# Attention over pairs of fields with a small tower: the side turn behind the first half of a set, scaling on ScalarE, four product sets, and a ring of 16 sets for the operand of the sums

## What was changed

- The side turn stands between A(s) and B(s) of its set, and no longer before A(s), on TensorE, ScalarE (where the field copies follow `relu("A", e)`) and in the order of the banks.
- `x` holds four sets of products and no longer three. In the loop VectorE forms products e+3 and e+4, and no longer e+2 and e+3; in an iteration with a side turn the side sums stand between the two, as before.
- The softmax weights are scaled by 1/total on ScalarE (`normalize`) and no longer on VectorE; the factor 100 goes into the tower's first weights.
- The last field's transpose, once a tile, is part of a side turn (`side_last`), and its copy moves from ScalarE to VectorE.
- `diag` is a ring of 16 sets and no longer holds 32; ScalarE fills it in 16 copies of eight sets a tile, and no longer in eight copies of eight or 24.
- In the head, 40 warm-up matmuls become 16 and two times 4 between the first transposes, the index addition is split, ScalarE makes the wrapped copies of all but the first set, and more products are formed ahead.

In the functions not shown, `product` waits for `main_done` of A of set s - X_RING, as before with X_RING as given, and for its `low`.

```diff
-    X_RING, SPLIT_RING, FM_RING = 3, 3, 3
+    X_RING, SPLIT_RING, FM_RING = 4, 3, 3
...
-    WARM_UP = 40
+    WARM_UP, WARM_BETWEEN = 16, 4
+    FIRST_INDEX = 16
+    LAST_TURN = 4
...
-    DIAG_FIRST = 2 * BSETS
-    DIAG_PIECES = 2 * GROUPS
+    DIAG_RING, DIAG_PART = 4 * BSETS, 2 * BSETS
+    DIAG_PIECES = GROUPS * TSETS // DIAG_PART
...
-        diag = sb("diag", [P, TSETS, GROUPS, FIELDS])
+        diag = sb("diag", [P, DIAG_RING, GROUPS, FIELDS])
...
         turns = []
         for s in range(SETS):
+            turns.append(("A", s))
             if s == 2:
                 turns.append(("S", 0))
             if s % BSETS == 0 and s > 0:
                 turns.append(("S", s // BSETS))
-            turns += [("A", s), ("B", s)]
+            turns.append(("B", s))
         turns += [("S", BLOCKS), ("S", BLOCKS + 1)]
         turn_of = {turn: n for n, turn in enumerate(turns)}
...
-        def last_tile(e):
-
-            return e // TSETS + 1 if e % TSETS == 0 and e // TSETS + 1 < TILES else None
+        def side_last(m):
+
+            return m // TBLOCKS + 1 if m % TBLOCKS == LAST_TURN and m // TBLOCKS + 1 < TILES else None
...
-        TOWER_DIAG = 3
+        TOWER_DIAG = (3, 5, 7, 8)
...
+                n, T, at = side_final(m), side_last(m), slot("S", m)
                 if n is not None:
-                    at = slot("S", m)
                     final(n, main_psum[:, at + 1:at + 3, :])
-
-            square = weights[:, 0:FIELDS * WRAPPED].rearrange("p (i j) -> p i j", j=WRAPPED)
+                if T is not None:
+
+                    dve.wait_ge(last_filled, T + 1)
+                    wait(dve, fields_copied, SIDE_COPIES * (TBLOCKS * (T - 1) - 1))
+                    nc.vector.tensor_copy(last_t[:, T % 2, :], main_psum[:, at + 1, 2 * MOVING:2 * MOVING + P]).then_inc(
+                        last_copied, 1)
...
-            def softmax_norm(T):
+            def softmax_scale(T):
 
                 dve.wait_ge(exp_done, T + 1)
-                nc.vector.reciprocal(total[:, 1:2], total[:, 0:1]).then_inc(scale_step, 1)
-                dve.wait_ge(scale_step, 2 * T + 1)
-                nc.vector.tensor_scalar(total[:, 2:3], total[:, 1:2], 100.0, None, ALU.mult).then_inc(scale_step, 1)
-                dve.wait_ge(scale_step, 2 * T + 2)
-                wait(dve, weights_turned, T)
-                scale = total[:, 2:3]
-                low_rows = SHIFTS + 1
-                for to, source in (
-                        (normed[:, 0:low_rows, :], square[:, 0:low_rows, 0:KEPT]),
-                        (normed[:, low_rows:KEPT, SHIFTS:KEPT], square[:, low_rows:KEPT, SHIFTS:KEPT]),
-                        (normed[:, low_rows:FIELDS, 0:SHIFTS], square[:, low_rows:FIELDS, FIELDS:WRAPPED]),
-                        (normed[:, KEPT, SHIFTS:KEPT], square[:, SHIFTS:KEPT, KEPT])):
-                    nc.vector.tensor_scalar(to, source, scale, None, ALU.mult).then_inc(normed_ready, 1)
+                wait(dve, normed_ready, NORM_OPS * T)
+                nc.vector.reciprocal(total[:, 1:2], total[:, 0:1]).then_inc(scale_ready, 1)
...
-            wrap_first(0)
+            wrap_first()
             product(0)
-            wrap_first(1)
             product(1)
-            wrap_first(2)
-            wrap_first(3)
+            product(2)
             for e in range(0, SETS, 2):
                 T, t = e // TSETS, e % TSETS
-                if e + 2 < SETS:
-                    product(e + 2)
-                m = side_before(e)
+                if e + 3 < SETS:
+                    product(e + 3)
+                m = side_within(e)
                 if m is not None:
                     side_sums(m)
-                if e + 3 < SETS:
-                    product(e + 3)
+                if 0 < e < SETS - 4:
+                    product(e + 4)
                 if t == 0 and T >= 1:
                     softmax_max(T - 1)
-                if e + 1 >= WHOLE:
+                if e + 1 >= WHOLE and e > 2:
                     remainder(e + 1)
                 if e + 2 < SETS:
                     remainder(e + 2)
+                if e == 0:
+                    remainder(3)
+                    product(4)
                 if t == 0 and T >= 1:
-                    softmax_norm(T - 1)
+                    softmax_scale(T - 1)
                 if t == 2 and T >= 1:
                     softmax_turn(T - 1)
                 if e == 2 * BSETS:
                     dve.wait_ge(tower_loaded, 80)
                     nc.vector.tensor_tensor(w1[:, 0, :], w1[:, 0, :], w1[:, 2, :], ALU.add).then_inc(w1_summed, 1)
+                    nc.vector.tensor_scalar(w1[:, 1, :], w1[:, 1, :], 100.0, None, ALU.mult).then_inc(w1_summed, 1)
...
-            def copy_last(T, bank):
-                act.wait_ge(last_filled, T + 1)
-                wait(act, fields_copied, SIDE_COPIES * (TBLOCKS * (T - 1) - 1))
-                nc.scalar.activation(last_t[:, T % 2, :], bank, ACT.Copy).then_inc(last_copied, 1)
-
-            def fill_diag(T, g, sets):
+            def fill_diag(T, part, g):
 
                 act.wait_ge(weights_turned, T + 1)
-                wait(act, final_filled, TBLOCKS * T)
-                q = slice(TSETS * g, TSETS * (g + 1))
-                nc.scalar.activation(diag[q, sets, g, :], normed_t[q, sets, :], ACT.Copy).then_inc(diag_ready, 1)
+                wait(act, final_filled, TBLOCKS * T + 2 * (part - 1))
+                q, at = slice(TSETS * g, TSETS * (g + 1)), DIAG_PART * (part % 2)
+                nc.scalar.activation(diag[q, at:at + DIAG_PART, g, :],
+                                     normed_t[q, DIAG_PART * part:DIAG_PART * (part + 1), :], ACT.Copy).then_inc(
+                                         diag_ready, 1)
 
             def diag_pieces(e):
 
-                T, t = e // TSETS - 1, e % TSETS - BSETS
-                if T < 0 or t < 0:
+                T, t = e // TSETS - 1, e % TSETS
+                if T < 0:
                     return
-                if t < BSETS:
-                    for g in (t, t + 1):
-                        fill_diag(T, g, slice(0, DIAG_FIRST))
-                elif t < BSETS + 2 * GROUPS:
-                    fill_diag(T, (t - BSETS) // 2, slice(DIAG_FIRST, TSETS))
+                if BSETS <= t < 2 * BSETS:
+                    for g in (t - BSETS, t - BSETS + 1):
+                        fill_diag(T, 0, g)
+                elif t >= DIAG_PART:
+                    fill_diag(T, t // DIAG_PART, t % DIAG_PART // 2)
...
+            def normalize(T, part):
+                act.wait_ge(scale_ready, T + 1)
+                wait(act, weights_turned, T)
+                to, source = norm_parts[part]
+                nc.scalar.activation(to, source, ACT.Copy, scale=total[:, 1:2]).then_inc(normed_ready, 1)
...
+            for v in range(BSETS - 1):
                 copy_first(v)
             act.wait_ge(consts_loaded, 32)
             for e in range(0, SETS, 2):
...
                     relu("B", e - 1)
                 if e + 1 >= WHOLE:
                     make_high(e + 1)
-                m = side_before(e)
+                relu("A", e)
+                if e == 0:
+                    copy_first(BSETS - 1)
+                m = side_within(e)
                 if m is not None:
                     copy_side(m)
-                relu("A", e)
-                if e + 2 < SETS:
+                if t == 2 and T >= 1:
+                    for part in (1, 2, 3):
+                        normalize(T - 1, part)
+                if 0 < e < SETS - 2:
                     make_high(e + 2)
                 if t == 0 and T >= 1:
                     exponentials(T - 1)
                 diag_pieces(e)
                 relu("B", e)
                 relu("A", e + 1)
-                if last_tile(e) is not None:
-                    copy_last(last_tile(e), scores_psum[:, 1, 0:P])
+                if e == 0:
+                    make_high(2)
+                if t == 0 and T >= 1:
+                    normalize(T - 1, 0)
             relu("B", SETS - 1)
             exponentials(TILES - 1)
+            for part in range(NORM_OPS):
+                normalize(TILES - 1, part)
             act.wait_ge(tower_loaded, 80)
             for job in range(len(TOWER_JOBS)):
                 tower(job)
-                if job == TOWER_DIAG:
-                    for g in (2, 3):
-                        fill_diag(TILES - 1, g, slice(0, TSETS))
+                if job in TOWER_DIAG:
+                    part = TOWER_DIAG.index(job)
+                    for g in range(2 if part == 0 else 0, GROUPS):
+                        fill_diag(TILES - 1, part, g)
...
+                if side_last(i) is not None:
+                    pe.wait_ge(last_copied, side_last(i) + 1)
...
-                if t == 0:
-                    wait(pe, exp_done, T)
-                    pe.wait_ge(last_copied, min(T + 2, TILES))
+                if t == 0 and T > 0:
+                    pe.wait_ge(exp_done, T)
+                elif t == 0:
+
```

(132 more changed lines are left out.)

## What the kernel has to compute

```python
e = jnp.stack([tbl_0[ids[:, 0]], ..., tbl_32[ids[:, 32]]], axis=1)      # 1024 x 33 x 128
row, col = np.triu_indices(33, k=1)                                     # 528 pairs
inner = e[:, row] * e[:, col]
fm = relu(einsum('bpd,ad->bpa', inner, attn_W) + attn_b)
scores = einsum('ba,bpa->bp', gnn_feature, fm)
attn = softmax(scores, axis=1)
attn_output = einsum('bp,bpd->bd', attn, inner) * 100.0
h = concatenate([gnn_feature, attn_output, gnn_feature], axis=1)        # 1024 x 384
h = relu(h @ W_top1 + b_top1); h = relu(h @ W_top2 + b_top2); y = h @ W_top3
```

## Where the time went without the edit

| | before |
|---|---|
| time, median of three runs | 1255.76 us (1255.63 to 1255.87) |
| profiled execution, its time / its span | 1254.24 / 1252.4 us |
| TensorE busy | 1224.8 us, 98% |
| VectorE busy | 1110.7 us, 89% |
| ScalarE busy | 1010.8 us, 81% |
| GpSimd busy | 448.9 us, 36% |
| TensorE busy in 0 to 32 us | 24.93 us |
| TensorE busy in 32 to 150 us | 111.27 us |
| TensorE busy in 600 to 750 us | 148.61 us |
| granted TensorE clock in all of these | 1.00 |

### Its profile

How to read it: one execution, slowest core, us unless ns; L and a number is a source line. 1 busy time by engine, 2 the same in 40 slices (tenths; PEclk the granted TensorE clock), 3 DMA queues, 4 the chain that set the end, 5 groups by cost and what they waited for, 6 DMA issues and landing times.

```text
span 1252.4 us, 22399 instructions
## 1 busy us (share of the span) xinstructions
PE 1224.8 (98%) x9156; PEld 916.1 (73%) x9156; DVE 1110.7 (89%) x726; ACT 1010.8 (81%) x1062; POOL 448.9 (36%) x400
## 2 busy tenths in 40 slices
PE   7999999999999999999999999999999999999999
PEld 6677767777777776777777777777767777677766
DVE  4888899999999999899999999999999999999963
ACT  3788789887898888888888878888888888888762
POOL 7755432323433334332442332532332332331000
PEclk9999999999999999999999999999999999999999
DMA  3100000000000000000000000000000000000000
GB/s 97 26 18 16 14 16 12 18 13 14 18 15 15 18 14 16 18 14 14 18 16 13 18 17 11 20 16 12 18 15 12 19 18 12 16 18 10 1 1 1
DMA packets 10638, 20.79 MB, mean 17 GB/s; under 512 B 5029, under 2 KB 5802, under 8 KB 10538
## 3 DMA queue, kind: packets, MB, share of 16 engines
q0 software_dynamic: 8448, 17.32, 5.5%
q1 hardware_dynamic: 1946, 2.05, 0.6%
q10 hardware_dynamic: 144, 0.00, 0.0%
HBM read 19.34 MB, written 0.00 MB: 15 GB/s over the span
## 4 chain that ended last, share of the span: by engine, by line
PE 84%; DVE 11%; ACT 3%; issue 2%; DVEq 0%; POOL 0%; ACTq 0%; POOLq 0%
PE main_psum L602 21%; PE scores_psum L638 16%; PE main_psum L592 14%; PE main_psum L594 12%; PE main_psum L593 12%; DVE x L338 6%; PE main_psum L655 3%; DVE low L345 3%; PE main_psum L726 2%; PE main_psum L669 2%; ACT fm L468 1%; DVE normed_t L396 1%; ACT high L476 1%; PE main_psum L677 1%; DVE neg_max L370 0%
## 5 line engine op out<-in xcount | busy, mean ns | idle before, releaser
L468 ACT ACTIVATE fm<-main_psum,attn_bias 128x1056 f32<-128x1056 f32 x512 | 584.4, 1142 | 190.7 <-PE main_psum L594 185.6
L338 DVE TENSOR_TENSOR x<-fields 128x2112 f32<-128x2112 f32 (+1 forms) x257 | 602.1, 2346 | 78.5 <-PE main_psum L594 38.8
L242 POOL DMA_INDIRECT emb<-table,index x256 | 375.4, 1466 | 625.5 <-PE main_psum L655 564.5
L592 PE MATMUL main_psum<-high,attn_w_high 128*128 128x352 f32 x1016 | 409.3, 403 | 11.2 <-DVE low L345 10.6
L345 DVE TENSOR_TENSOR low<-x,high 128x1408 fp32r<-128x1408 f32 x254 | 400.7, 1619 | 3.9 <-ACT high L476 3.6
L602 PE MATMUL main_psum<-x,attn_w 128*128 128x352 f32 x1028 | 357.7, 470 | 9.3 <-ACT fm L468 7.5
L476 ACT ACTIVATE high<-x 128x1408 fp32r<-128x1408 f32 x254 | 348.4, 1372 | 4.6 <-DVE x L338 4.6
L594 PE MATMUL main_psum<-low,attn_w_high 128*128 128x352 f32 x1016 | 328.4, 323 | 0.0
L593 PE MATMUL main_psum<-high,attn_w_low 128*128 128x352 f32 x1016 | 327.5, 322 | 0.0
L592 PEld LDWEIGHTS main_psum<-high,attn_w_high 128*128 128x128 f32 x1016 | 191.1, 188 | 105.7 <-ACT fm L468 28.4
L638 PE MATMUL scores_psum<-fm,gnn_col 128*32 128x264 f32 x4096 | 254.4, 389 | 0.0
(11 more groups left out here) (60 smaller groups left out, 330.8 us busy)
## 6 DMA issues: line engine op xcount, KB each, us to landing
emb<-table,index POOLq DMA_INDIRECT x256, 2.9
w<-w_top SPq DMA_DIRECT2D x1, 768.0 KB, 4.5
gnn<-gnn_t SPq DMA_DIRECT2D x1, 512.0 KB, 3.5
w<-w_top SPq DMA_DIRECT2D x1, 512.0 KB, 5.4
weighted<-ids_cols SPq DMA_DIRECT2D x1, 132.0 KB, 2.3
last_emb<-table,index POOLq DMA_INDIRECT x8, 4.1
attn_w<-attn_w_t SPq DMA_DIRECT2D x1, 64.0 KB, 2.0
out<-result SPq DMA_DIRECT2D x4, 0.9 KB
```

Of the source, the lines that this page charges most:

```text
L242: nc.gpsimd.indirect_dma_start(out=emb[:, n % EMB_RING, v, :], out_offset=None, in_=table, in_offset=bass.IndirectOffsetOnAxis(ap=index[:, ...
L338: nc.vector.tensor_tensor(to.rearrange("p (g k i) -> p g k i", g=rows, k=SHIFTS), left, right, ALU.mult).then_inc(product_ready, 1)
L468: nc.scalar.activation(fm[:, s % FM_RING, HALF * part:HALF * (part + 1)].rearrange("p (c n) -> p c n", c=3), main_psum[:, at:at + 3, 0:CHU ...
L592: nc.tensor.matmul(to, attn_w_high[:, :], h, start=True, stop=False)
```

## Expected

The prediction took TensorE, busy 98% of the span, to bound the kernel, and summed 1255.8 + 65 + 7 + 2 + 6 - 10.6 - 3 to about 1322 us, range 1296 to 1332.

## On the chip

Change in run time: +2.7%.

The changed kernel takes 1289.83 us (median of four runs, 1288.41 to 1290.31) beside 1255.7 us for the kernel before on the same chip: 2.7% slower, ratio 1.0271 with a 95% interval of 1.0253 to 1.0288. The profiled execution spans 1288.2 us, 35.8 us more than before. The direction and the mechanism of the forecast came true, its size didn't: 34 us and not 66.

The account below looks back on a forecast made before the run.

Parts of the forecast that it names:

- the chain: VectorE behind the side turn: sums, product e+4, then remainder of e+1; hand-over 5.7 us, TensorE needing it in 4.4 to 4.8.
- the early blocks without sums: Nine early side turns: field copies, now behind relu A, are the late part, about +7 us over the waits of before.
- It stalls about 1.2 us in each side turn with sums, 54 of them: +65 us: TensorE waiting for the remainder that ends A(e+1): about 1.2 us in each of 54 side turns, +65 us.
- most of the 10.6 us of waits for remainders: TensorE's waits for remainders: most of 10.6 us given back, since scaling leaves VectorE; the sum subtracts 10.6.
- tile turns and last fields: Added costs: about 2 us for the last-field copy on VectorE, about 6 us for the maximum at tile turns.
- The head: Start of the kernel, where 40 warm-up matmuls held the first transposes until 12.1 us: about 3 us given back.
- The 16 small copies of the ring: The ring of 16 sets and its small copies: claimed to stay hidden, with no time added.
- The rival: Product sets one further ahead hide the late sums, so no stall arises: 1243 us; chance of faster 0.09.

## Review

### Why the prediction was right about the direction and wrong about the size

**The main cause.** The side turn moved from before A(e) to behind it. VectorE can then form the side sums only after A(e) and the side turn, and product and remainder follow in its queue; TensorE needs that remainder to end A(e+1), and stalls 1.0 us in every block with sums, which makes a block 0.81 us longer and 54 blocks 43.7 us. Shown from both sides: with the moved turn alone, put into the kernel before, the time was 1289.85 us beside 1255.84, and plain blocks took 19.1 us as in the changed kernel (1289.83 us); with the turn put back before A and all else of the change kept, it was 1241.66 us. With the turn where the change has it, but the remainder ahead of the sums on VectorE, plain blocks fell from 19.11 to 18.25 us.

**Right: the chain.** The prediction named sums, product e+4 and remainder behind the side turn as the chain, and one stall a turn. The trace has exactly that: sums at 670.91, product at 672.27, remainder at 674.54, TensorE on at 676.21. It also said that the field copies, now behind relu A, hold the product in the early blocks without sums: with only the copies put ahead of that relu, these blocks fell from 19.0 to 17.95 us and the later ones not at all.

**Wrong: "It stalls about 1.2 us in each side turn with sums, 54 of them: +65 us".** This term was mis-sized: the 54 blocks got 43.7 us longer, 0.81 us each. The stall is 1.0 us. The chain behind the side turn takes 5.41 us from the start of the scores, where 5.7 was reckoned: the sums take 1.47 us of it up to the product's start (670.80 to 672.27) and not 1.65, and the product 2.27 up to the remainder and not 2.36. The sum also took the whole stall as lost. But 0.15 us of it is made up right behind: from the late pass to the next plain chunks TensorE took 2.05 us (676.21 to 678.26), and 2.20 where the remainder stood ahead of the sums and nothing stalled. The last 0.05 us is the moved turn itself: without a stall a plain block took 18.25 us with it and 18.30 before. So the 0.81 is 1.02 less 0.15 less 0.05, to 0.01 us. A term that is a difference of two chains of 5.7 and 4.5 us, times 54, turns an error of 0.2 us into 10 us.

**Wrong: "most of the 10.6 us of waits for remainders" as what is given back.** The 10.6 us were read from the list of waits, but what tile turns cost the kernel before is 18.8 us: the two blocks at a tile turn took 19.57 and 19.50 us where a plain one took 18.30, and 1.7 of the 10.6 us isn't at a tile turn at all but near 35 us of the span. Matmul ends are modelled and the pipelined matmuls ahead of a wait reach into it, so the list books less than the delay: in the changed kernel it has 0.57 us for a stall of 1.0. In the changed kernel tile turns and last fields add 11.4 us, where 8 were forecast. That is 7.4 us given back on balance, where the forecast comes to 2.6 (10.6 less 8).

**Small terms.** The head gave 3.6 us (3 forecast), as the first side turn's transposes stand at 21.86 and not 25.43 us. (The first transposes of all, which the forecast puts at 12.1 us, stand at 12.20 in the trace; the rows it names don't show them.) The first eight blocks lost 4.0 us, where 7 were forecast for nine: six of them lost 0.7 to 0.8 us each, as forecast, but the first gained 0.5 us and the second lost only 0.3. The tail was 1.0 us shorter. The 16 small copies of the ring cost nothing that can be seen on TensorE: with the side turn put back and the ring kept, plain blocks took 18.30 us as before.

**The rival.** That four product sets hide the late sums was wrong for the reason given: product e+4 goes into the buffer that A(e) has to leave first, so it can't go ahead of the side turn's sums in time, and in the program it stands behind them. With the turn moved, plain blocks took 19.1 us with three sets and with four alike. That the 1243 us named for this side are near what the change gives with the side turn put back (1241.66 us) bears nothing of it out, since there the sums aren't late.

### What to carry to other kernels

Before moving work on the busiest engine, follow what the other engines do in their fixed order with its result: here 1.4 us of sums came into a chain with little to spare, on an engine that was idle 11% of the time, and the cure is the order on that engine (or a place for the work one long matmul stretch earlier), not more buffers. Where a start has two conditions that end within 0.05 us of each other, taking one away alone shows next to nothing; try both. And size a repeated stall from the length of the repeated block, not from the list of waits, which showed 0.57 us for a stall of 1.0.

### What the runs showed of the hardware that was not expected

A single long wait of TensorE halved its clock, in most cases only after work had resumed. In the kernel with the remainder ahead of the sums the wait was 2.48 us up to 613.46; the granted clock was 1.00 until 614.0, 0.62 in the next microsecond and 0.50 (1.2 GHz) from 615 to 617.4, and a group of four plain matmuls took 2.35 us and not 1.35. All seven tile turns of that kernel show it, after waits of 2.39 to 2.48 us, and the wait and the slow clock together make such a block about 4.2 us longer. The changed kernel shows it once, at its first tile turn: after a wait of 2.18 us up to 173.33 the clock was 0.50 from 175 to 178, and the block took 21.53 us where later ones at tile turns take 20.22. At those its waits are at most 1.4 us, and the clock stays at 1.00.

The length in the list doesn't decide it alone. With the side turn put back, a wait of 1.98 us for a DMA up to 20.62 was followed by a clock of 0.50 from 21 to 24. The kernel before has a wait of 2.16 us up to 18.87, and its clock stayed at 1.00. With the moved turn alone, put into the kernel before, the clock fell within a wait of 3.76 us, to 0.50 from 35.3, and was still there at 42, 6 us after work had resumed at 35.99.

The Trainium skill, in "TensorE: Matmul & The Clock Gate", section "HAM oscillation — how this bites in real kernels", describes a kernel whose waits for DMA, about 3 to 5 us each, send the clock back to half rate anew at every tile. The trace agrees that it comes anew each time, in seven of seven tile turns of one kernel, but there after shorter waits, of 2.39 to 2.48 us.
